# Constant multiplications of TensorE in eight waits of the front, chosen by round

### What is the reference?

```python
gray = einsum('bchw,c->bhw', x, gray_w)
edge = |conv(gray, scharr)|.sum(axis=1) / 2                 # tokens, 256 x 256 an image
# block 0, in the front; every sub-block is on a layer norm, with a residual
q, k, v = split(xn @ w_qkv.T + b_qkv)                        # 16 heads of 16
proj = einsum('bhtd,rhdm->rbhtm', z / norm(z), omega)        # z is q, then k
feat = proj**2 * exp(proj * sqrt_2s - s) * constants         # 64 features a head
out = causal(qf @ kf.T) @ v / max(qf . cumsum(kf), 1e-6)     # then @ w_out.T + b_out
y = quantize_e4m3(xn) @ ffn_w.T
# block 1: its projections are in the front, the rest is behind it
q, k, v = short_conv(xn @ Wq.T), short_conv(xn @ Wk.T), short_conv(xn @ Wv.T)   # then silu, delta rule
h = h + moe(...)                                             # 8 experts, top 2
```

### What does the change do?

Only TensorE's program changes. Constants are added ahead of waits: two ahead of the second features of image 0 and three of image 3; six for three at value 1 of round 0, ten for six at value 0 of rounds 1 and 3; in round 3 and in round 4 ahead of the turning of `on`; in round 4 ahead of the turning of the context, of the output projection, of both pieces of the feed-forward, and of the wait for its result; and ahead of the last turning (`xn3`) four in round 2, two in round 3, eleven for ten in round 4. At the turning of `x8b` two waits swap their order.

```diff
@@ feature(f)
                     else:
+                        if f == 1 and b in (0, NB - 1):
+                            awake(psc[:, 0, 0:T], 3 if b else 2)
                         pe.wait_ge(s_fe, at(b, f, FP))
@@ 
+                CONSTANTS = {(0, 1): 6, (1, 0): 10, (3, 0): 10}
@@ value(z)
-                    awake(ppv[:, z % 2, :], 3 if z else 6)
+                    awake(ppv[:, z % 2, :], CONSTANTS.get((b, z), 3 if z else 6))
                     pe.wait_ge(s_att, at(b, 2 * z + 2, HP))
@@ round b, part c
                 if c:
+                    if b == NB:
+                        awake(psc[:, 0, 0:T], 2)
                     turn_ctx(1, p)
...
                 if c:
+                    if b >= NB - 1:
+                        awake(psc[:, 0, 0:T], 3 if b < NB else 2)
                     pe.wait_ge(s_on, at(p, 2, 2))
...
                 if c:
+                    if b == NB:
+                        awake(psc[:, 0, 0:T], 3)
                     pe.wait_ge(s_onT, at(p, 1))
...
                 if c:
+                    pe.wait_ge(*ptr_left)
+                    if b == NB:
+                        awake(ptr[:, 0:T], 3)
                     pe.wait_ge(s_x8b, at(p, 1))
-                    pe.wait_ge(*ptr_left)
...
                 if c:
+                    if b == NB:
+                        awake(pf[:, 0, 0:T], 1)
                     pe.wait_ge(s_x8T, at(p, 1))
...
                 if c:
+                    if b == NB:
+                        awake(pf[:, 0, 0:T], 2)
                     pe.wait_ge(s_y16, at(p, 1))
-                    if b == NB:
-                        awake(ptr[:, 0:T], 10)
+                    if b >= NB - 2:
+                        awake(ptr[:, 0:T], {NB - 2: 4, NB - 1: 2, NB: 11}[b])
                     pe.wait_ge(s_xn3, at(p, 1))
```

### Where does the old version spend its time?

The page is one execution under the profiler, slowest core; times in us unless marked ns, Lnnn a source line. Parts: engine busy times, 40 slices in busy tenths (PEclk is TensorE's granted clock), DMA queues, the critical chain, the costliest instruction groups (busy, mean ns, idle before and its releaser), DMA issues. The chain is left out here.

```text
span 577.6 us, 9118 instructions; the slowest of 8 cores (564.4 to 577.6 us)
## 1 busy us (share of the span) xinstructions
PE 482.6 (84%) x3520; PEld 352.4 (61%) x3520; DVE 349.7 (61%) x782; ACT 204.7 (35%) x363; POOL 192.2 (33%) x231
## 2 busy tenths in 40 slices
PE   9999968989999789787777667776988897969995
PEld 7776646656666566565555323434767676859884
DVE  6153577655498628855889985871444467525424
ACT  0025312612351243224449487741101121315433
POOL 0200100113412630150518898995100021703440
PEclk9999799989999796998795778895999597889998
DMA  5702000100000000000006354705255000461125
GB/s 142 195 0 57 2 0 4 55 1 19 1 2 1 19 0 2 0 19 1 18 38 110 74 114 110 167 8 135 49 160 188 1 2 0 166 192 47 56 74 183
DMA packets 57676, 34.82 MB, mean 60 GB/s; under 512 B 39663, under 2 KB 53889, under 8 KB 57441
## 3 DMA queue, kind: packets, MB, share of 16 engines
q1 hardware_dynamic: 55924, 30.10, 19.7%
q0 software_dynamic: 1488, 4.08, 2.0%
q10 hardware_dynamic: 221, 0.06, 0.1%
HBM read 23.33 MB, written 12.88 MB: 63 GB/s over the span
## 5 line engine op out<-in xcount | busy, mean ns | idle before, releaser
L58 POOL TENSOR_TENSOR idle_pool<-idle_pool 1x1 f32<-1x1 f32 x14 | 4.8, 342 | 204.4 <-DVE ln_mv L928 202.7
L962 DVE TENSOR_TENSOR att<-p_ab,causal 128x768 f32<-128x768 f32 x32 | 30.4, 951 | 31.1 <-PE p_ab L1344 31.0
L1344 PE MATMUL p_ab<-feats 64*128 64x256 f32 (+1 forms) x256 | 31.1, 363 | 7.1 <-DVE att L962 7.1
L1344 PEld LDWEIGHTS p_ab<-feats 64*128 64x128 f32 x256 | 23.1, 195 | 18.7 <-DVE att L962 9.3
L2334 POOL DMA_INDIRECT scr_rows_of_tokens<-m_y_of_slot,m_y_row_of x19 | 18.3, 963 | 37.3 <-DVE m_y_of_slot L2440 37.3
L1184 ACT ACTIVATE fsq<-p_ab,sqscale 128x1024 f32<-128x1024 f32 x16 | 17.8, 1115 | 35.1 <-PE p_ab L1325 35.1
L1279 PE MATMUL p_c<-idle_pe 128*128 128x256 f32 x120 | 30.2, 393 | 0.0
L2047 PE MATMUL p_d<-head_then_expert_weights,qkv_of_images 128*128 128x512 f32 x36 | 23.3, 733 | 3.7 <-ACT qk_causal_then_lead_in L1947 3.4
L1940 ACT ACTIVATE head_then_expert_weights<-qkv_of_images,head_sum 128x256 f32<-128x256 f32 x64 | 26.3, 497 | 0.0
L1279 PE MATMUL p_ab<-idle_pe 128*128 128x256 f32 x96 | 26.2, 436 | 0.0
L1478 PE MATMUL p_pair<-xT,w 128*128 128x256 f32 x96 | 24.6, 409 | 0.9 <-ACT xT L1245 0.7
(11 more groups left out here) (358 smaller groups left out, 1197.9 us busy)
## 6 DMA issues: line engine op xcount, KB each, us to landing
head_then_expert_weights<-in_w_in SPq DMA_DIRECT2D x1, 2048.0 KB, 10.2
head_then_expert_weights<-in_w_dn SPq DMA_DIRECT2D x1, 2048.0 KB, 16.7
xin<-in_x SPq DMA_DIRECT2D x12, 132.0 KB
xin<-in_x SPq DMA_DIRECT2D x24, 65.0 KB
scr_rows_of_slots<-scr_rows_of_slots SPq DMA_DIRECT2D x3, 516.0 KB, 9.8
scr_lanes_k<-d_kk_of_chunks SPq DMA_DIRECT2D x3, 512.0 KB, 2.6
f_slots_then_y_of_images<-scr_rows_of_tokens SPq DMA_DIRECT2D x3, 512.0 KB, 5.1
f_slots_then_y_of_images<-scr_rows_of_slots SPq DMA_DIRECT2D x2, 645.0 KB, 7.7
```

The costliest lines, as they stand in the source:

```text
L962: nc.vector.tensor_tensor(att[:, w % 2, :, :], psc[:, :, 0:T + P], causal[:, :].unsqueeze(1).to_broadcast([P, 2, T + P]), ALU.mult).then_i ...
L1344: last = mm(psc[:, i, cols], feats[rows, 1, PAIR_OF[w], keys], feats[rows, 0, PAIR_OF[w], queries], start=True, stop=True)
```

### What were the times without the change?

| what | value |
|---|---|
| time, median of 3 runs | 576.19 us (573.53 to 578.62) |
| the profiled execution's own time | 579.45 us |
| span of its slowest core (core 1), which the page shows | 577.6 us |
| spans of the 8 cores | 564.4 to 577.6 us |
| mean granted TensorE clock, core 1 | 0.891 of full speed |
| TensorE busy, core 1 | 482.6 us (84%) |
| VectorE busy, core 1 | 349.7 us (61%) |
| constants of L1279 into p_c, p_ab | 120 and 96 records, 30.2 and 26.2 us |

### What was predicted before the run?

TensorE and VectorE were taken to hand tiles over in turn, TensorE at its lower clock in five stretches; of 12 us gained over the rounds 5 were counted: 576.2 - 5 = 571.2 us, predicted 571, range 565 to 577 us.

### Did it help?

New time over old: 0.9927, so faster.

The changed kernel takes 573.77 us (median of 20 runs, 567.78 to 612.19), the kernel before 576.54 us (20 runs, 573.53 to 582.27). The ratio is 0.9927, 95% interval 0.9899 to 0.9956: 0.7% faster, some 4.2 us. The profiled execution of the change took 569.18 us.

A forecast was written before the change was run, and what follows sets the result against it.

The forecast's parts named there:

- The constants themselves cost next to nothing: In the waits of the rounds: about 39 added constants, 0.48 us each, take some 19 us of TensorE, nearly all idle time.
- The clock stays up: Round 3's block of constants gives back 1.8 us and the last output projection 1.5 us if TensorE keeps its full clock.
- The gross gain, 12 us: Over the rounds: 3 us in each of rounds 0, 3 and 4, 1.5 in each of 1 and 2.
- The discount, from 12 to 5 us: Beside slow stretches: busy VectorE makes TensorE's gain another wait, low stretches may move on; 5 us reach the kernel's end.
- The way to the other side: Clock falls a little later; constants cost 0.78 us each, overrunning waits by 0.5 to 1 us in six places; about 580 us.

### Why was the prediction right, and where it was right for a wrong reason?

The main cause of the measured 0.7% is TensorE's clock, twice: the constants keep it at 1.00 through the whole front, which makes the front 13.3 us shorter (mean of the cores, read from when the same VectorE instructions end), and then a granted clock of 0.81 takes the larger part back: 7.3 us between 300 and 460 us in the profile, where all eight cores have it. 571 us were predicted, with a range of 565 to 577 us; 573.77 us were measured.

- **The constants themselves cost next to nothing.** Predicted: 39 of them, 19 us of TensorE at 0.48 us each, nearly all in idle time. They are there (78 more records, two to a constant), and TensorE is busy only 12.4 us longer on the slowest core, as other records of the front got shorter at the full clock. The waits of 2.09 and 2.43 us that they were to fill shrank to 0.27 and 0 us. Right.
- **The clock stays up.** Predicted as the case to count on. It was 0.50 in 60 to 65 and in 220 to 225 us on the slowest core and is 1.00 in both; on all eight cores the stretches at 0.50 ahead of 277 us are gone. (On the slowest core there were six of them in the front before, where five were counted; the sum doesn't use the count.) Twelve constant records that took 4.67 us take 2.86, the last output projection 1.97 in place of 3.48. Right. The Trainium skill, in "TensorE: Matmul & The Clock Gate", Part 1 (the HAM clock gate), says that the array's default is a gated clock of 1.2 GHz and that activity releases it to 2.4 GHz; the trace agrees in that the last output projection, behind a wait of 1.66 us, ran at 0.50 before and took 3.48 us, and runs at 1.00 and takes 1.97 us where constants fill the wait.
- **The gross gain, 12 us.** Measured 13.3 us. By rounds, 0 to 4, the mean of the cores gained 3.4, 1.4, 0.8, 5.2 and 2.5 us, where 3, 1.5, 1.5, 3 and 3 were predicted. Round 3 was undersized by 2.2 us. With the last round's constants left out the front was 11.0 us shorter, with those alone 2.3 us: the parts add up. Nearly right.
- **The discount, from 12 to 5 us, was the step that failed.** It was argued that VectorE, busy 4.97 of 5 us beside a slow stretch, would swallow TensorE's gain inside the front, and that low stretches would move on. Neither happened: the round with the busy VectorE gained most, 5.2 us, no low stretch was left ahead of 277 us, and the whole 13.3 us reached the end of the front. The loss came after it, in stages that the change doesn't touch, where the granted clock was 0.81 from 278 to about 438 us. In the change with its constants set to zero one pair of cores had 0.81 and six cores hadn't, in one execution: between 300 and 460 us the lead of core 3 over the kernel before fell from 13.5 us to 1.9 us, and the mean of all eight stayed at 13.2 us. That kernel took 560.71 and 562.51 us. Over the four profiles of the whole change each core takes 6.6 to 11.9 us longer for the same work of VectorE between 300 and 460 us where it has 0.81 than where it hasn't, 9.4 us in the mean. In another run of the unedited change 0.81 came on all cores from 480 to 485 us almost to the end instead, matmuls of the experts took 439 ns in place of 385, and 9.8 us were lost there. That the forecast net gain, 5 us, came near the measured 4.2 us was therefore luck, two errors that cancel: no loss where one was assumed, and one of the same size where none was looked for.
- **The way to the other side**, about 580 us with the clock falling all the same and the waits overrun, didn't come about: no core has a stretch at 0.50 ahead of 277 us.

On the level of 0.81 the Trainium skill has a rule, in "TensorE: Matmul & The Clock Gate", Part 1, in the note on the peak-current limiter: once three cores of a die run dense matmuls, the whole die is taken to 13/16 of its clock, 1.95 GHz. The level agrees with these traces (13/16 is 0.8125). The extent doesn't: it came and went by pairs of cores, 2 and 3 with it while 0 and 1 of the same die never had it; and all eight cores ran at 1.00 up to 277 us before it came, or up to 480 us but for stretches at 0.50. Here the measurement decides. The same note says that zero operands don't trip it; with the constants at zero six cores of eight had it on one chip and two of eight on another, but the kernel's other operands were not zero, so no run here tests that sentence.

What stays open is what makes 0.81 come. In the timing of the change 40 pairs of cores of 48 had it, and where the change and the kernel before ran side by side on one chip 7 pairs of 8 against 4 of 16, so a front at full clock may make it more frequent. But the kernel before had it on 5 pairs of 8 there with its constants set to zero, low stretches in the front and all, and on another chip the change with zeros and the change without the last round's constants had it on 1 pair of 8 each. Whether the change brings it is open; that a core which has it loses some 7 to 12 us is shown. The most that was seen without it is the change with zeros in an execution where no core's mean clock (0.930 or more) shows it: 560.71 us, against 575.87 us in the median for the kernel before on that chip.

### What carries over to other kernels?

Constants in a wait that is longer than they are cost nothing that showed here, and held TensorE's clock at 1.00 for the real work behind them; size them by the idle time ahead of the work that waits (here 0.48 us each), round by round. But look at the granted clock of the stages behind as well, on every core: a level between the two (0.81 here) in a stage that the change doesn't touch is a loss to be booked apart from the change's own gain. To find where a gain ends up, compare the ends of the same instructions of an engine whose program is unchanged, and compare cores of one execution, or one core over several executions, that differ in the clock.

### What was not expected of the hardware?

- A third level of the granted clock, 0.81, held by pairs of cores (0 and 1, 2 and 3, 4 and 5, 6 and 7), interrupted by stretches at 0.50. It comes at one of two places of the program: in the kernel before at 291 us (to 450 us; with zeros at 290 to 294 us, to 452 to 457 us), with the change at 278 to 280 us (to 437 to 440 us), which is the same place, 13 us earlier; or behind 492 us without the shorter front, behind 480 us with it, almost to the end. Two cores that had it early had it again for 8 and 10 us from 549 us on.
- Chips differ in how often they grant it: pairs of the kernel before had it in at most 3 of 44 cases on one chip and in 4 of 16 on another, and it took 575.87 us in the median on the one and 576.00 to 584.04 us on the other.
- The front ran at full clock on all eight cores for 277 us in each of the four profiles with the whole change, with TensorE busy in 8 or 9 tenths of every slice of the slowest core; no level under 1.00 came inside it.
